# Output stage by image instead of by pair of images, with stale slots for dropped picks and four row buffers

**Profiler page.** One profiled execution on the slowest core, in us unless ns is written; L12 is line 12 of the kernel. 1 busy time (PEld: TensorE's weight loads), 2 busy tenths in 40 slices (PEclk: granted clock), 3 DMA queues, 4 the chain that ended last, 5 costly groups with the idle time before them and its releaser, 6 DMA issues. The chain is left out here.

```text
span 6420.3 us, 68952 instructions
## 1 busy us (share of the span) xinstructions
PE 4800.9 (75%) x20564; PEld 2697.5 (42%) x20564; DVE 2372.8 (37%) x4527; ACT 1458.8 (23%) x3608; POOL 3683.3 (57%) x3625
## 2 busy tenths in 40 slices
PE   9999998110667879787798769156787777678779
PEld 4655568100334445444454435033444433334434
DVE  0012237991112222222222212255555455555542
ACT  2233346410222323232233223000100000010001
POOL 0000000006787878787878770777877777777770
PEclk9999999555888989898899889578999888889989
DMA  8887779822233333232233222433345699999991
GB/s 170 185 186 194 194 184 272 288 91 82 90 96 102 110 97 105 82 94 83 85 100 88 78 64 64 128 107 107 108 137 117 108 112 113 109 108 131 114 81 35
DMA packets 840383, 770.16 MB, mean 120 GB/s; under 512 B 594481, under 2 KB 668173, under 8 KB 836051
## 3 DMA queue, kind: packets, MB, share of 16 engines
q1 hardware_dynamic: 666322, 466.30, 26.7%
q0 software_dynamic: 109312, 198.40, 23.0%
q10 hardware_dynamic: 64512, 102.79, 4.6%
HBM read 440.11 MB, written 385.75 MB: 129 GB/s over the span
## 5 line engine op out<-in xcount | busy, mean ns | idle before, releaser
L1075 POOL DMA_INDIRECT y_ring<-ye,index_o x1568 | 1713.9, 1093 | 461.9 <-issue 461.6
L759 POOL DMA_INDIRECT xe<-chunk,index x1568 | 1539.7, 982 | 477.4 <-issue 476.8
L1108 PE MATMUL cp<-padded,taps_o 128*128 128x448 f32 x4032 | 1607.5, 557 | 57.1 <-DVE padded L1294 49.8
L1108 PEld LDWEIGHTS cp<-padded,taps_o 128*128 128x128 f32 x4032 | 778.6, 196 | 813.5 <-issue 783.7
L888 ACT ACTIVATE hid<-hid_ps,b_cols 128x448 f32<-128x448 f32 x1120 | 709.2, 633 | 1663.3 <-PE hid_ps L842 1564.9
L850 PE MATMUL y_ps<-hid,w_sb 128*128 128x448 f32 x2240 | 917.4, 554 | 0.4 <-DVE yt L913 0.4
L842 PE MATMUL hid_ps<-xt,w_sb 128*128 128x448 f32 x2240 | 890.7, 541 | 1.5 <-DVE xt L907 1.5
L1239 DVE SCALAR_TENSOR_TENSOR z<-y_ring,gates,z 128x128 f32<-128x128 f32 x1568 | 432.7, 348 | 630.1 <-DMA y_ring<-ye,index_o 613.6
L907 DVE COPY xt<-xt_ps 128x448 f32<-128x448 f32 x280 | 175.0, 625 | 1281.7 <-PE xt_ps L833 1279.1
L471 POOL MEMSET zeros<- 98x512 f32 x1 | 0.5, 524 | 1108.3 <-POOLq L105 1108.3
L1172 ACT ACTIVATE outb<-cp,shift,s 128x448 f32<-128x448 f32 x224 | 162.1, 724 | 1981.3 <-PE cp L1108 1438.6
(11 more groups left out here) (189 smaller groups left out, 3753.3 us busy)
## 6 DMA issues: line engine op xcount, KB each, us to landing
xe<-zeros SPq DMA_DIRECT2D x16, 3920.0 KB
rows_in<-xe SPq DMA_DIRECT2D x280, 224.0 KB, 2.6
ye<-rows_out SPq DMA_DIRECT2D x280, 224.0 KB, 2.3
xin<-in_x_dram SPq DMA_DIRECT2D x256, 196.0 KB
conv<-rows ACTq DMA_DIRECT2D x256, 196.0 KB
pix<-conv SPq DMA_DIRECT2D x224, 224.0 KB, 5.0
xn<-hat SPq DMA_DIRECT2D x112, 448.0 KB, 4.4
chunk<-xn POOLq DMA_DIRECT2D x112, 448.0 KB, 3.8
```

Source lines behind the costliest of these rows:

```text
L759: pool.indirect_dma_start(out=xe[:, :], out_offset=bass.IndirectOffsetOnAxis(ap=index[ch][:, c, j:j + 1], axis=0), in_=chunk[ch][:, j * C: ...
L1075: pool.indirect_dma_start(out=y[ch][c][:, j * C:(j + 1) * C], out_offset=None, in_=ye[:, :], in_offset=bass.IndirectOffsetOnAxis(ap=index[ ...
L1108: last = pe.matmul(cp[i % 2][:, 0:HB * W], taps[:, t, :], padded[b][:, img, hb * HB + kh:hb * HB + kh + HB, kw:kw + W], start=(t == 0), st ...
```

**Timings so far.**

| | before |
|---|---|
| median of 3 runs | 6422.22 us |
| profiled execution, own time | 6422.06 us |
| its span | 6420.3 us |
| output phase, first gather to last issue of a gather | 4035.2 to 6252.9 us |
| TensorE matmul busy, whole span | 4800.9 us (75%) |
| VectorE / ScalarE busy | 2372.8 (37%) / 1458.8 us (23%) |
| GpSimd busy | 3683.3 us (57%) |
| GpSimd's queue of indirect DMAs | 109312 packets, 198.40 MB |
| DMA share, 4300 to 4500 us / 5900 to 6100 us | 0.38 / 0.94 |
| granted TensorE clock, 5900 to 6100 us | 0.92 |

**Computes.**

```python
# block 1: depthwise 7x7 conv, LayerNorm, then a mixture of 8 experts, two picks a token
slot = where(pos < cap, expert * cap + pos, E * cap)     # a pick over the capacity is dropped
yf = concatenate([expert_outputs.reshape(E * cap, C), zeros((1, C))])
gate = where(keep, weight, 0.0)
moe = (yf[slot] * gate[:, None]).reshape(T, K, C).sum(1)
x = input + x_skip + layer_scale * moe
# block 2: means over rows and columns of one image, a small MLP, sigmoids, 3x3 conv, Silu
x_h = x.mean(3) + x[..., :w//2].mean(3) + x[..., :w//4].mean(3)     # x_w in the same way
y = h_swish(bn(w1 @ concat([x_h, x_w]) + b1))
out = conv3x3(x * sigmoid(ww @ y_w + bw) * sigmoid(wh @ y_h + bh), wc) + bc
out = bn(out); out = out * sigmoid(out)
```

**Patch.** The output phase goes image by image: pooling, attention and scaling follow chunk 3 for the first image and chunk 6 for the second; the convolution of image 0 of a pair is placed in the second half of the same pair, that of image 1 in the first half of the next. VectorE's `sums` of a chunk come right before its own `add`. The index of a dropped pick is now out of bounds, so that the DMA leaves the old content of the ring's slot, which the gate of zero multiplies; the ring is cleared once, by GpSimd, in the first pair. The bound is held in a register set once. The clearing of `padded` goes from GpSimd to VectorE. Rows that go out have four buffers.

```diff
-            sp.dma_start(ye[DROP:DROP + 1, :], zeros[0:1, 0:C]).then_inc(zeroed, 16)
-            sp.wait_ge(zeroed, 16 * (ZD + 1))
+            sp.wait_ge(zeroed, 16 * ZD)
...
-    A = 2 * H + 2 * W
+    A = H + W
     HB = 8
-    NB = 2 * (H // HB)
+    IB = H // HB
+    NB = 2 * IB
+    OUTS = 4
+    LAST_CHUNK = (NCHK // 2, NCHK - 1)
...
-    BEFORE = [2, 1, 2, 1, 2, 1, 1]
+    BEHIND = [2, 2, 1, 0, 2, 3, 0]
...
-        quarter = sb("quarter", [C, 2, 2, H, 4])
-        pool_t = sb("pool_t", [C, 2, 2, H])
+        quarter = sb("quarter", [C, 2, H, 4])
+        pool_t = sb("pool_t", [C, 2, H])
         pooled = sb("pooled", [C, A])
         att = [sb(f"att{i}", [RED, A]) for i in range(2)]
         weigh = sb("weigh", [C, A])
-        outb = [sb(f"outb{i}", [C, HB * W]) for i in range(2)]
+        outb = [sb(f"outb{i}", [C, HB * W]) for i in range(OUTS)]
...
-            for b in range(2):
-                last = pool.memset(padded[b][:], 0.0)
-            last.then_inc(margins_set, 1)
+            limit = pool.to_reg(s["DROP"] - 1)
...
+                    if first:
+
+                        pool.memset(y_ring[:, ch * 2 * CC:(ch + 1) * 2 * CC], 0.0).then_inc(cleared, 1)
+                        pool.wait_ge(cleared, ch + 1)
                     for j in range(CHK):
                         for c in range(2):
                             pool.indirect_dma_start(
                                 out=y[ch][c][:, j * C:(j + 1) * C], out_offset=None, in_=ye[:, :],
                                 in_offset=bass.IndirectOffsetOnAxis(ap=index[ch][:, c, j:j + 1], axis=0),
-                                bounds_check=s["DROP"], oob_is_err=False).then_inc(y_in[ch], 16)
+                                bounds_check=limit, oob_is_err=False).then_inc(y_in[ch], 16)
...
-                i = 0
+                def bank(img, i):
+
+                    if img == 1:
+                        conv_bank(g, b, i, first)
+                    elif not first:
+                        conv_bank(g - 1, 1 - b, IB + i, first_prev)
+
+                img, i = 0, 0
                 for ch in range(NCHK):
-                    if not first:
-                        for _ in range(BEFORE[ch]):
-                            conv_bank(g - 1, 1 - b, i, first_prev)
-                            i += 1
                     nn, q = g * NCHK + ch, (b + ch) % 2
                     pe.wait_ge(z_ready, nn + 1)
                     if not (first and ch < 2):
...
                     for j in range(CHK):
                         tr = pe.transpose(tp[q][:, j * C:(j + 1) * C], z[ch][:, j * C:(j + 1) * C], ident[:])
                     tr.then_inc(tp_done, 1)
-                if not first:
-                    for _ in range(2):
-                        conv_bank(g - 1, 1 - b, i, first_prev)
+                    for _ in range(BEHIND[ch]):
+                        bank(img, i)
                         i += 1
-                pe.wait_ge(pooled_ready, g + 1)
-                pe.matmul(ap[0:RED, 0:A], w1_t[:], pooled[:], start=True, stop=True).then_inc(att1_done, 1)
-                if not first:
-                    conv_bank(g - 1, 1 - b, i, first_prev)
-                    i += 1
-                pe.wait_ge(att_ready, g + 1)
-                pe.matmul(ap[:, A:A + 2 * H], wh_t[:], att[0][:, 0:2 * H], start=True, stop=True)
-                pe.matmul(ap[:, A + 2 * H:2 * A], ww_t[:], att[0][:, 2 * H:A], start=True, stop=True).then_inc(att2_done, 1)
-                if not first:
-                    conv_bank(g - 1, 1 - b, i, first_prev)
-                    i += 1
-                    assert i == NB
-
+                    if ch in LAST_CHUNK:
+                        bank(img, i)
+                        at = g * 2 + img
+                        pe.wait_ge(pooled_ready, at + 1)
+                        pe.matmul(ap[0:RED, 0:A], w1_t[:], pooled[:], start=True, stop=True).then_inc(att1_done, 1)
+                        bank(img, i + 1)
+                        assert i + 2 == IB
+                        pe.wait_ge(att_ready, at + 1)
+                        pe.matmul(ap[:, A:A + H], wh_t[:], att[0][:, 0:H], start=True, stop=True)
+                        pe.matmul(ap[:, A + H:2 * A], ww_t[:], att[0][:, H:A], start=True, stop=True).then_inc(att2_done, 1)
+                        img, i = 1, 0
...
-            for i in range(NB):
-                conv_bank(PR - 1, 1, i, False)
+            for i in range(IB):
+                conv_bank(PR - 1, 1, IB + i, False)
...
-                img, hb = divmod(i, H // HB)
-                o = i % 2
+                img, hb = divmod(i, IB)
+                turn, o = divmod(b * NB + i, OUTS)
                 act.wait_ge(conv_done, g * NB + i + 1)
-                if not (fresh and i < 2):
-
-                    act.wait_ge(out_done[o], g * (8 * NB) + ((i - o) * 8))
+                if not (fresh and b == 0 and i < OUTS):
+
+                    act.wait_ge(out_done[o], (g - b) * (16 * NB // OUTS) + turn * 16)
                 act.activation(outb[o][:], cp[i % 2][:, 0:HB * W], ACT.Silu,
                                bias=shift2[:, 0:1], scale=s2[:, 0:1]).then_inc(conv_read, 1)
                 act.wait_ge(conv_read, g * NB + i + 1)
                 act.dma_start(out_v[:, bass.ds(g * 2 + img, 1), hb * HB * W:(hb + 1) * HB * W],
                               outb[o][:].unsqueeze(1)).then_inc(out_done[o], 16)
+            def weights(at):
+                act.wait_ge(att2_done, at + 1)
+                act.activation(weigh[:, 0:H], ap[:, A:A + H], ACT.Sigmoid, bias=vec["bh"][:, 0:1])
+                act.activation(weigh[:, H:A], ap[:, A + H:2 * A], ACT.Sigmoid,
+                               bias=vec["bw"][:, 0:1]).then_inc(weigh_ready, 1)
+
             def body(g, b, first, last_pair, first_prev=False):
                 if not first:
-                    for i in range(13):
+                    for i in range(IB, NB):
                         conv_out(g - 1, 1 - b, i, first_prev)
-                act.wait_ge(att2_done, g + 1)
-                act.activation(weigh[:, 0:2 * H], ap[:, A:A + 2 * H], ACT.Sigmoid, bias=vec["bh"][:, 0:1])
-                act.activation(weigh[:, 2 * H:A], ap[:, A + 2 * H:2 * A], ACT.Sigmoid,
-                               bias=vec["bw"][:, 0:1]).then_inc(weigh_ready, 1)
-                if not first:
-                    conv_out(g - 1, 1 - b, 13, first_prev)
+                weights(g * 2)
+                for i in range(IB):
+                    conv_out(g, b, i, first)
+                weights(g * 2 + 1)
...
+            for b in range(2):
+                last = dve.memset(padded[b][:], 0.0)
+            last.then_inc(margins_set, 1)
...
-            def body(g, b, first, last_pair):
-                if first:
-                    sums(g, 0)
-                for ch in range(NCHK):
-                    if ch + 1 < NCHK:
-                        sums(g, ch + 1)
-                    elif not last_pair:
-                        sums(g + 1, 0)
-                    add(g, b, ch)
-                dve.wait_ge(added, g * NCHK + NCHK)
-                steps.round(g)
-
-                dve.tensor_reduce(quarter[:, 0].rearrange("c n h q -> c (n h q)"),
-                                  summed[b][:].rearrange("c (a r) -> c a r", r=W // 4), AX_X, ALU.add)
-                for img in range(2):
-                    view = summed[b][:, img * HW:(img + 1) * HW].rearrange("c (q r w) -> c w q r", q=4, w=W)
-                    last = dve.tensor_reduce(quarter[:, 1, img], view, AX_X, ALU.add)
-                steps.done(last)
+            def attend(g, b, img):
+
+                at = g * 2 + img
+                image = summed[b][:, img * HW:(img + 1) * HW]
+                steps.round(at)
+                dve.tensor_reduce(quarter[:, 0].rearrange("c h q -> c (h q)"),
+                                  image.rearrange("c (a r) -> c a r", r=W // 4), AX_X, ALU.add)
+                steps.done(dve.tensor_reduce(quarter[:, 1], image.rearrange("c (q r w) -> c w q r", q=4, w=W), AX_X, ALU.add))
                 full, halfw, quart = 1.0 / W, 2.0 / W, 4.0 / W
-                steps.done(dve.tensor_tensor(pool_t[:], quarter[:, :, :, :, 2], quarter[:, :, :, :, 3], ALU.add))
+                steps.done(dve.tensor_tensor(pool_t[:], quarter[:, :, :, 2], quarter[:, :, :, 3], ALU.add))
                 steps.done(dve.tensor_scalar(pool_t[:], pool_t[:], full, None, ALU.mult))
-                steps.done(dve.scalar_tensor_tensor(pool_t[:], quarter[:, :, :, :, 1], full + halfw, pool_t[:], ALU.mult, ALU.add))
-                dve.scalar_tensor_tensor(pooled[:].rearrange("c (d n h) -> c d n h", d=2, n=2), quarter[:, :, :, :, 0],
+                steps.done(dve.scalar_tensor_tensor(pool_t[:], quarter[:, :, :, 1], full + halfw, pool_t[:], ALU.mult, ALU.add))
+                dve.scalar_tensor_tensor(pooled[:].rearrange("c (d h) -> c d h", d=2), quarter[:, :, :, 0],
```

(49 more changed lines are left out.)

**Outcome.** New time over old: 1.0159, so slower.

The changed kernel takes 6523.76 us (median of 8 runs, 6522.97 to 6525.81) against 6422.70 us for the kernel before on the same chip (6415.63 to 6426.92): a ratio of 1.0159, 95% interval 1.0148 to 1.0170, or 101 us more. The profiled execution has a span of 6523.0 us. The output phase starts where it did (its first load at 4024.7 us, before at 4022.2), so the difference lies in it. Its first gather even starts 7.4 us earlier (4027.8 instead of 4035.2 us), as GpSimd no longer clears `padded` ahead of it.

The account below looks back on a forecast made before the run. The VectorE-TensorE loop was to bound the output phase: pair 0's attention ends near 4200 us, 15 pairs at 147 make 2205, then scaling 10, seven banks 48, last store 3: about 6466 us, range 6350 to 6530.

Parts of the forecast that it names:

- the gathers lose the pace: Output phase: the VectorE-TensorE loop at 147 us a pair exceeds the gathers' 136 and becomes the pace.
- I add 3 us a pair: TensorE banks after an idle stretch: slow start, one bank taking 9.68 us instead of 6.8, charged 3 us a pair.
- One image was put at 72 us: Output-phase loop for one image: idle stretch, banks, transposes, add, reductions and attention steps sum to 72 us, 144 a pair.
- The idle stretch itself: TensorE after the bank beside the attention: idle about 15 us an image through weights, scaling, sums and transposes.
- the last seven banks: End of the output phase: seven convolution banks after the last scaling, put at 48 us.
- The difference of 44 us: Whole kernel: forecast 6466 us, slower because the longer period takes more than the tail gives back; slower had chance 0.68.
- the longer period: Output-phase loop: each pair takes 11 us longer, more in all than the tail's gain.
- The 136: Output phase before: GpSimd's 1568 gathers at 1.093 us plus 0.295 us of issue, about 136 us a pair.
- The tail: After the last gather: reductions, attention and 14 banks in 95.0 us; halving this gives back some 70 us.
- The cheaper gathers: GpSimd gathers lose register move and dropped rows: nothing gained if the loop paces, 45 us from moves in the rival case.
- The rival: Output phase: more TensorE-VectorE overlap keeps the gathers' pace; half the tail goes, moves gain 45 us: about 6310 us; faster had 0.23.

**Why the direction was right and the size too small.**

The prediction was 6466 us, 44 us slower; 6523.8 us was measured, 101 us slower. The time lay in the range, but the slowdown is 2.3 times the forecast.

**The main cause: a serial loop between TensorE and VectorE became the pace of the output phase.** By image, with no sums ahead and one bank of convolution placed between the two attention matmuls, each image passes through bank, Silu, weights, scaling, sums, transposes, five banks, add and reductions in one chain. That makes 150.3 us a pair where the gathers had set 140.2. That it is the order, and not the doubled small work, is shown by moving one bank an image behind the second attention matmul (its Silu behind the weights), with the same operations: 6340.5 us instead of 6523.8 (on another chip), with 139.2 us a pair, and the waits of the sums for gathers back at 476.7 us from 4300 to 6100 us, where the kernel after had none. With only VectorE's sums a chunk ahead again it took 6435.9 us and 143.3 us a pair; with both edits, 6346.1 us.

**That the gathers lose the pace: right.** The prediction set 147 us a pair for the loop against some 136 for the gathers. In the trace the sums' waits for gathers fell from 613.6 to 56.4 us over the whole output phase.

**The failed step: "I add 3 us a pair" for banks after an idle stretch.** This term was mis-sized. One image was put at 72 us (idle with the transposes behind it 15 and 0.8, five banks 34, other transposes 2, add, reductions and first attention matmul 13.1, one bank 7), plus 1.5 for the slow start; it takes 75.1. Away from idle stretches the terms hold: add, reductions and small steps with the matmul took 13.1 us (5085.77 to 5098.91), three banks in a row 20.30. What follows one does not: the transposes took 1.75 us instead of 0.8, the next two banks 14.93 instead of 13.6, the attention bank 8.6 to 9.0 instead of 6.8 to 7. Together that is 0.9 + 1.3 + 1.9 = 4.1 us an image, 8 us a pair, where 3 stood. The idle stretch itself was priced about 1 us an image too long (14.1 us measured, 5033.12 to 5047.24), which hid some 2 us a pair, so the period missed by 3.3 us. Over 15 pairs this is 50 us of the 57 us that the forecast lacked; the rest is the start of the first pair (about 3 us; its second scaling starts at 4206.4 us) and the last seven banks (50.4 instead of 48). The granted clock, by windows of the kernel after (stretch, its length, TensorE busy, PEclk, DMA share, GB/s), shows where it comes from:

```profile
5018.30:5023.90 5.60, 0.00 (x0) 0.74 0.17 54
5024.49:5033.12 8.63, 8.63 (x20) 0.81 0.06 14
5033.12:5047.20 14.08, 0.56 (x4) 0.67 0.09 26
5049.00:5056.50 7.50, 7.50 (x17) 0.82 0.25 73
5056.50:5063.90 7.40, 7.40 (x22) 1.00 0.16 48
5064.69:5084.99 20.30, 20.30 (x56) 1.00 0.25 70
```

The granted clock has two levels, 0.50 and 1.00 (1.2 and 2.4 GHz), and a value between them is a stretch with both. In finer windows it falls to 0.50 in each of the two idle stretches of an image. The bank between the attention matmuls starts at 0.50 (5024.5 to 5027 us) and has 1.00 from 5028 us on; after the long stretch the transposes (5047 to 5049 us) and the first 2 us of the next bank run at 0.50, and from 5052 us on it is 1.00. So TensorE pays for a slow start twice an image. The Trainium skill, "TensorE: Matmul & The Clock Gate", Part 1, puts it as "the default state is throttled, and activity releases the throttle"; the rows agree. The prediction had read a bank at 9.68 us after an idle stretch in the kernel before; it charged that once a pair instead of twice an image.

**The difference of 44 us was also worked out against the wrong pace.** The prediction's words are that the tail gives back some 70 us and the longer period, by 11 us a pair, takes more. Over 15 pairs that is 165 - 70 = 95 us, not 44. The two do not agree because 6466 us is a sum of priced steps, and 6422 us is measured: the kernel before ran at 140.2 us a pair and not at the 136 that the prediction gave it. The 136 are the 98 gathers alone; computing their indices (7 times 0.37 us) makes it 138.6, which is what GpSimd took. Both periods were put too low, by 3.3 and 4.2 us, so their difference, 11 us, is near the measured 10.1. That 95 us come close to 101 is partly luck, as these errors cancel.

**The tail: right in kind, too large by some 15 us.** Halving it was to give some 70 us. From the last transposes to the last bank's end it is 83.4 instead of 138.8 us, 55 less: seven banks fewer behind the last scaling (50.4 instead of 95.0 us) and half the reductions.

**The cheaper gathers: no cause of the slowdown, but not as stated.** The prediction credited them in its rival case with 45 us for the missing register move. In the kernel before with only the gathers' part of the change (dropped picks skipped, the bound in a register, `padded` cleared by VectorE) the gaps between gathers stayed (460.2 us for 1568, against 461.6), so the move was hidden. That kernel still took 6391.7 us, 31 us less than 6422.7. About 8 us of it is the clearing that GpSimd no longer does ahead of the first gather. The most part, 19 us behind the last gather, had no term in the prediction, a relief of the DMA queues: the stores of rows had held ScalarE for 542.6 us, 15 to 23 us each near the last pair, and no longer did. So on the order of pairs the stale picks gain, and the new order more than takes it back: 6523.8 against 6391.7 us, 132 us, across two chips.

**The rival, about 6310 us if TensorE and VectorE overlap enough for the gathers to keep the pace,** did not come true for the kernel as changed, and describes what the moved bank brings, 6340.5 us; the 45 us of the register move were not there.

**What to carry to other kernels.**

When work is split finer to shorten a tail, follow one unit of it through all engines in program order and add up the chain: if its period exceeds that of the engine that set the pace, every unit pays and the tail pays back once. Put independent work behind the operation that starts a chain on other engines, not ahead of it; moving one bank was worth 183 us here (11.1 us a pair), and the look-ahead was then worth nothing. On TensorE charge each idle stretch separately for the slow start behind it, and do not count on the whole of a wait that is taken away. Price the kernel before by the same rows as the kernel after, and compare that with its measured time first: here it would have shown that 136 us a pair were too few.

**What the runs showed of the hardware.**

The reads of dropped picks were dear, and dearer the more there were. In the kernel before they all read one 512-byte row of zeros. In windows of 400 us from 4300, 4700 and 5100 us the software queue moved the same there, 18.51, 18.16 and 18.75 MB, but its share of the DMA engines rose from 21.6% over 30.2% to 77.8%. With the dropped picks skipped (the order of pairs otherwise kept) it was 12.21, 9.19 and 5.19 MB for 12.3%, 9.2% and 5.6%. So a megabyte of kept rows cost 1.0 to 1.1% of the window in each, and a megabyte of the row of zeros (an estimate from the differences) 1.5%, 2.3% and 5.3%, while its part of the bytes grew from a third to over two thirds. That is also why the share rose late in the phase: later tokens find more experts full. The number of rows alone does not explain it, as the bytes stayed the same; reads of dropped picks spread over many rows, which would show that it is the common row, were not tried.

From 5500 to 6100 us the share is 73.4% for 27.28 MB and without these reads 5.9% for 7.87 MB, 3.6 times as much a megabyte ((73.4/27.28)/(5.9/7.87)). Other queues suffered with it: the load of `z` landed in 15.3 us, without them in 4.1. The Trainium skill, "DMA: Bandwidth & Descriptors", section "SWDGE vs HWDGE vs iDMA", says that each DMA engine goes round between its queues in turn, with those of GpSimd's software path and of the hardware path among them, which fits. It would also fit that the kernel before varied by 66 us on one chip (11 on the other) and the four kernels without these reads by at most 6.

GpSimd's time of an indirect DMA did not depend on how many rows it moved: the median was 1004 ns with all rows read and with the dropped ones skipped. Setting the bound's register for each DMA (a move of 29 ns) was wholly hidden: the gaps between 1568 gathers were 461.6 us with it and 460.2 without.
